# First four qkv tiles of each batch projected in the preceding batch's expert stage; row maxima from the sixth FFN step

### What is the reference?

```python
def reference(x, ...):                       # x: (4, 1024, 256), float32
    xn = layernorm(x)
    # branch 1: attention and experts
    h = rmsnorm(xn, attn_norm_w)
    q, k, v = h @ w_q, h @ w_k, h @ w_v      # 16 query heads, 4 kv heads, 16 wide
    q, k = apply_rope(q), apply_rope(k)
    attn = softmax(causal(q @ k.T / 4))
    x1 = xn + (attn @ v) @ w_o
    hm = rmsnorm(x1, moe_norm_w)
    scores = softmax(hm @ gate_w)            # top 2 of 8 experts, weights rescaled
    moe = sum over the top 2 of score * ((silu(hm @ w1[e]) * (hm @ w3[e])) @ w2[e])
    s = x1 + moe
    # branch 2: FFN, inner width 704
    f = ((silu((xn @ gate_w2.T) * gate_s) * ((xn @ up_w.T) * up_s)) @ down_w.T) * down_s
    return x + s * silu(f)
```

### What was edited?

The first four tiles of qkv (`AHEAD = 4`) of batch b + 1 are projected in the expert stage of batch b, beside experts 12, 13 and 15 and behind them, and the first pair is rotated beside expert 14. For batch 0 the four projections and the rotation of the first pair stand in the weight loading. In the FFN stage each turning of parts comes one step earlier, and steps j = 0 and 1 project tiles 4 to 7. Row maxima start in step 5 instead of 6, and the six of a step stand one at a time: one ahead of each half of the up product and of the down product, the remaining two behind the down product, where before two stood ahead of the up product and two ahead of each half of the down product. Setup on GpSimd is reordered a little, and the transposes of batch 0's second chunk go to other banks.

```diff
-    (11, "b"): [("xt", 1)], (12, "b"): [("norm", 1)], (13, "b"): [("xt", 2)], (14, "a"): [("finish", 0, 0)],
-    (14, "b"): [("xt", 3)], (15, "a"): [("finish", 0, 1)],
+    (11, "b"): [("xt", 1)], (12, "b"): [("norm", 1), ("qkv", 0)], (13, "a"): [("qkv", 1)], (13, "b"): [("xt", 2)],
+    (14, "a"): [("finish", 0, 0), ("rope", 0)], (14, "b"): [("xt", 3)], (15, "a"): [("finish", 0, 1)],
+    (15, "b"): [("qkv", 2)],
 }
-EARLY_FROM, EARLY = 6, 6
+BEHIND_EXPERTS = [("qkv", 3)]
+EARLY_FROM, EARLY = 5, 6
+AHEAD = 4
...
+        def qkv_bank(i):
+            return ps_spare[:, 1 if i < AHEAD else 0, :]
...
     # GpSimd, ahead of batch 0
+            pool.wait_ge(small_in, 16 * 7)
+            for i in range(AHEAD):
+                rope(0, i)
             pool.wait_ge(w_lo_done, len(staged))
...
     # ScalarE, ahead of batch 0
             high(1)
-            take_norm(-1, 2, 0)
-            take_norm(-1, 3, 1)
-            for n in range(2, len(staged)):
+            act.wait_ge(gmul_done.sem, gmul_done.at(0, 0))
+            take_qkv(0, 0)
+            take_norm(-1, 2)
+            take_norm(-1, 3)
+            high(2)
+            take_qkv(0, 1)
+            high(3)
+            take_qkv(0, 2)
+            take_qkv(0, 3)
+            for n in range(4, len(staged)):
                 high(n)
...
     # VectorE, ahead of batch 0, behind the low halves of the FFN weights and ahead of the flag
                     nc.vector.reduce_max(low_max[:, 3:4], low_max[:, 0:3], AX_X).then_inc(ffn_low_max, 1)
+                    dve.wait_ge(small_in, 16 * 7)
+                    rope(0, 0)
...
     # VectorE, FFN stage
                 for j in range(CHUNKS * FM):
+                    if 2 * j < TILES:
+                        part_rest(2 * j)
                     if 1 <= j <= TILES // 2:
-                        part_rest(2 * j - 2)
-                    if 2 <= j <= TILES // 2 + 1:
-                        part_low(2 * j - 3)
-                    if 2 * j < TILES:
-                        rope(2 * j)
-                    for s in early[j][0]:
+                        part_low(2 * j - 1)
+                    if 2 * j + 2 < TILES:
+                        rope(b, 2 * j + 2)
+                    for s in early[j][:2]:
                         spare_step(s)
...
     # TensorE, ahead of batch 0
-            for q in range(NORM_JOBS):
-                if q >= 2:
-                    pe.wait_ge(xlo_done.sem, q - 1)
-                turn_norm(-1, q, q % 2)
+            for q in range(KD):
+                turn_norm(-1, q)
+            pe.wait_ge(w_lo_done, 1)
+            project(0, 0)
+            for q in range(KD, NORM_JOBS):
+                turn_norm(-1, q)
+            for i in range(1, AHEAD):
+                project(0, i)
...
     # TensorE, FFN stage
                     for k in range(KD):
-                        for s in between[2 * k:2 * k + 2] if k < KD - 1 else between[2 * k:]:
+                        for s in between[k:k + 1]:
                             spare_step(s)
                         ins = three(ps_acc[:, k, :], fdown, hd, lambda a, _: a[:, m, k * P:(k + 1) * P],
                                     lambda a, _: a[:, j % 2, :], [0], first=(m == 0), last=(m == FM - 1),
                                     without="a" if whole else None)
                     ins.then_inc(fd_ps.sem, 1)
-
-                project(0)
-                project(1)
+                    for s in between[KD:]:
+                        spare_step(s)
...
-                    if 1 <= j <= TILES // 2:
-                        turn_parts(2 * j - 2)
-                    if 2 * j + 2 < TILES:
-                        project(2 * j + 2)
-                    for s in early[j][0]:
+                    if 2 * j < TILES:
+                        turn_parts(2 * j)
+                    if 2 * j + AHEAD < TILES:
+                        project(b, 2 * j + AHEAD)
+                    for s in early[j][:1]:
                         spare_step(s)
...
-                    three(ps_main[:, 2 + j % 2, :], fup, xnT, w_of, x_of, range(KD),
-                          without="a" if whole else None).then_inc(fu_ps.sem, 1)
+                    for k in range(KD):
+                        for s in early[j][1:2] if k else []:
+                            spare_step(s)
+                        ins = three(ps_main[:, 2 + j % 2, :], fup, xnT, w_of, x_of, [k], first=(k == 0),
+                                    last=(k == KD - 1), without="a" if whole else None)
+                    ins.then_inc(fu_ps.sem, 1)
...
     # TensorE, expert stage, end
                 down2(N_EX - 2)
+                pe_side(BEHIND_EXPERTS)
                 pe_side([("finish", CHUNKS - 1, u) for u in range(2)])
                 down2(N_EX - 1)
```

More of the change, by code:

```diff
@@ L148, in early_steps @@
     part = lead[EARLY * (j - EARLY_FROM):EARLY * (j - EARLY_FROM + 1)] if j >= EARLY_FROM else []
-    return part[:2], part[2:]
+    return part
 def micro_steps(steps):
@@ L200, in build @@
     early = [early_steps(plan, j) for j in range(CHUNKS * FM)]
-    late = plan[sum(len(a) + len(b) for a, b in early):-1]
+    late = plan[sum(len(e) for e in early):-1]
     last_turn = plan[-1]
@@ L462, in blocks, with norm_bank @@
                     t[:, NH * HD:QK].rearrange("p (a r h) -> p a r h", a=1, r=HD))
+        def qkv_bank(i):
+            return ps_spare[:, 1 if i < AHEAD else 0, :]
+        def norm_bank(b, q):
+            return ps_spare[:, 1, :] if b >= 0 else ps_spare[:, q, :] if q < KD else ps_acc[:, q - KD, :]
         def gate_bank(c, u):
@@ L646, in factors @@
                     .then_inc(ratt_done.sem, 1)
-            for c in range(CHUNKS):
-                factors(-1, c, link)
             nc.gpsimd.memset(identb[:, :], 0.0).then_inc(out_sem.sem, 1)
@@ L652, in _ @@
             nc.gpsimd.memset(vt[:, :, :, :], 1.0).then_inc(gmul_done.sem, 1)
+            for c in range(CHUNKS):
+                factors(-1, c, link)
             nc.gpsimd.memset(cT[:, :, :], 0.0)
@@ L664, in _, with rope @@
                            allow_small_or_imprecise_dtypes=True).then_inc(consts, 1)
+            def rope(b, i):
+                pool.wait_ge(qkv_out.sem, qkv_out.at(b, i + 1))
+                if i >= 2:
+                    pool.wait_ge(rope_done.sem, rope_done.at(b, i - 1))
+                cos = cos_t[:, i, :].rearrange("p (a r h) -> p a r h", a=1, h=1)
+                for o, s in zip(blocks(ra[:, i % 2, :]), blocks(qk[:, i % 4, :])):
+                    last = nc.gpsimd.tensor_tensor(o, s, cos.to_broadcast(list(o.shape)), ALU.mult)
+                last.then_inc(ra_done.sem, 1)
+            pool.wait_ge(small_in, 16 * 7)
+            for i in range(AHEAD):
+                rope(0, i)
             pool.wait_ge(w_lo_done, len(staged))
-            pool.wait_ge(small_in, 16 * 7)
             def body(b):
@@ L676, in link @@
                     wait_apart(pool, pchain, b * PCHAIN + k[0])
[L678 to L685, removed]
                 def pool_side(steps):
@@ L699, in pool_side @@
                             factors(b, at[0], link)
+                        elif kind == "qkv" and b + 1 < B:
+                            rope(b + 1, at[0])
                 def max_parts(s):
@@ L724, in ones_below_k @@
                     ready = sum(s[0] == "max" and s[3] == len(units[s[2]]) - 1 for j in range(TILES)
-                                for s in early[j][0] + early[j][1])
+                                for s in early[j])
                     if ready:
@@ L730, in ones_below_k @@
                     pool.wait_ge(ones_done, 1)
-                rope(0)
-                rope(1)
                 for j in range(CHUNKS * FM):
-                    for i in (2 * j + 2, 2 * j + 3):
+                    for i in (2 * j + AHEAD, 2 * j + AHEAD + 1):
                         if i < TILES:
-                            rope(i)
+                            rope(b, i)
                     if b == 0 and j == TILES:
@@ L744, in body @@
                                             ALU.subtract).then_inc(flo_done.sem, 1)
-                    for s in early[j][0] + early[j][1]:
+                    for s in early[j]:
                         max_parts(s)
@@ L766, in body @@
                     pool_side(BESIDE_EXPERTS.get((n, "b"), []))
+                pool_side(BEHIND_EXPERTS)
                 assert k[0] == PCHAIN, k[0]
@@ L773, in _, with take_norm @@
         def _(act):
-            def take_norm(b, q, bank):
+            def take_norm(b, q):
                 c, k = divmod(q, KD)
                 act.wait_ge(xt_ps.sem, xt_ps.at(b, q + 1))
-                nc.scalar.activation(xnT[0][:, k, c * CH:(c + 1) * CH], ps_spare[:, bank, :], ACT.Copy)\
+                nc.scalar.activation(xnT[0][:, k, c * CH:(c + 1) * CH], norm_bank(b, q), ACT.Copy)\
                     .then_inc(xhi_done.sem, 1)
@@ L787, in high, with take_qkv @@
                 last.then_inc(w_hi_done, 1)
+            def take_qkv(b, i):
```

(133 more changed lines are left out.)

### Where does the old version spend its time?

One profiled execution on the slowest core, in us unless ns is written; L12 is line 12 of the kernel. 1 busy time (PEld: TensorE's weight loads), 2 busy tenths in 40 slices (PEclk: granted clock), 3 DMA queues, 4 the chain that ended last, 5 costly groups with the idle time before them and its releaser, 6 DMA issues.

```text
span 1174.2 us, 18673 instructions
## 1 busy us (share of the span) xinstructions
PE 1051.0 (90%) x6624; PEld 631.6 (54%) x6624; DVE 824.9 (70%) x2036; ACT 582.7 (50%) x905; POOL 373.5 (32%) x696
## 2 busy tenths in 40 slices
PE   1588999999998999899998999999999889999997
PEld 1465343368875434337886533335888543333786
DVE  6668888455676888835767788855577688883565
ACT  4453665644353465572335266564335346657242
POOL 6234422132443331223434332212254233112342
PEclk9999999999999999999999999999999999999999
DMA  7275000000119000000025600000011910000002
GB/s 197 67 81 56 2 3 1 20 19 1 57 62 120 9 2 2 1 20 18 18 90 67 70 2 2 2 19 19 1 54 54 116 22 2 2 1 20 19 19 72
DMA packets 49920, 41.30 MB, mean 35 GB/s; under 512 B 9825, under 2 KB 49313, under 8 KB 49825
## 3 DMA queue, kind: packets, MB, share of 16 engines
q1 hardware_dynamic: 49824, 40.08, 19.1%
HBM read 19.74 MB, written 4.19 MB: 20 GB/s over the span
## 4 chain that ended last, share of the span: by engine, by line
PE 60%; DVE 22%; issue 5%; ACT 5%; DMA 3%; SPq 3%; POOL 2%; DVEq 0%; ACTq 0%
PE ps_main L1304 18%; PE ps_acc L1304 10%; PE ps_acc L1564 8%; PE ps_spare L1366 8%; PE ps_main L1538 6%; DVE ps_spare L1078 5%; DVE mxa L1081 5%; PE ps_spare L1304 3%; ACT pexp L910 3%; DMA qs<-qkT 2%; DVE sgf L1124 2%; PE ps_spare L1388 1%; SPq L584 1%; PE ps_spare L1598 1%; SPq L586 1%
## 5 line engine op out<-in xcount | busy, mean ns | idle before, releaser
L910 ACT ACTIVATE pexp<-ps_main 128x1024 f32<-128x1024 f32 (+3 forms) x384 | 293.3, 809 | 172.9 <-PE ps_main L1538 170.6
L1366 PE MATMUL ps_spare<-ks,qs 96*128 96x512 bf16 (+3 forms) x768 | 223.9, 331 | 41.1 <-DVE mxa L1081 12.0
L1081 DVE TENSOR_REDUCE mxa<-ps_spare 128x1 f32<-128x512 f32 (+2 forms) x304 | 198.6, 686 | 56.1 <-PE ps_spare L1370 27.2
L756 POOL TENSOR_SCALAR_AFFINE_SELECT pexp<-pexp 128x256 f32<-128x256 f32 x256 | 103.0, 410 | 355.9 <-ACT pexp L910 353.9
L1366 PEld LDWEIGHTS ps_spare<-ks,qs 96*128 96x128 bf16 x768 | 70.8, 97 | 221.1 <-DVE mxa L1081 77.0
L1538 PE MATMUL ps_main<-qs,ks 99*128 99x512 bf16 (+3 forms) x768 | 175.4, 327 | 5.0 <-ACT pexp L910 4.6
L1078 DVE CUSTOM_DVE_ANT_0 ps_spare<-ps_spare,causal 128x384 f32<-128x384 f32 (+1 forms) x256 | 156.3, 641 | 22.0 <-PE ps_spare L1366 20.5
L1564 PE MATMUL ps_acc<-pexp,vt 128*32 128x512 f32 (+3 forms) x1536 | 163.3, 498 | 1.0 <-POOL pexp L756 0.8
L764 POOL TENSOR_TENSOR gu_lo<-sgm,gu_hi 128x512 fp32r<-128x512 f32 x64 | 83.0, 1297 | 202.2 <-ACT gu_hi L929 202.2
L929 ACT ACTIVATE gu_hi<-sgm 128x512 fp32r<-128x512 f32 x64 | 40.5, 632 | 167.2 <-DVE sgm L1285 167.2
L1538 PEld LDWEIGHTS ps_main<-qs,ks 99*128 99x128 bf16 x768 | 65.6, 98 | 69.9 <-ACT pexp L910 33.7
(11 more groups left out here) (220 smaller groups left out, 2126.4 us busy)
## 6 DMA issues: line engine op xcount, KB each, us to landing
xr<-in_L_attn_x_dram SPq DMA_DIRECT2D x100, 128.0 KB, 2.2
qs<-qkT SPq DMA_DIRECT2D x96, 128.0 KB, 7.9
out_dram<-x SPq DMA_DIRECT2D x16, 256.0 KB, 2.3
ks<-qkT SPq DMA_DIRECT2D x48, 64.0 KB, 6.5
stage_w<-in_L_attn_w_dram SPq DMA_DIRECT2D x4, 512.0 KB, 4.9
stage_w<-in_L_attn_w_dram SPq DMA_DIRECT2D x1, 1024.0 KB, 5.8
stage_w<-in_L_ffn_gate_w_dram SPq DMA_DIRECT2D x1, 704.0 KB, 6.0
stage_w<-in_L_ffn_up_w_dram SPq DMA_DIRECT2D x1, 704.0 KB, 7.4
```

Of the source, the lines that this page charges most:

```text
L756: nc.gpsimd.affine_select(out=v, in_=v, compare_op=ALU.is_ge, fill=0.0, base=0, pattern=[[0, 2], [1, P]], channel_multiplier=-1)\
L910: nc.scalar.activation(pexp[:, n % 4, :, 0:w], ps_main[:, 2 * pr:2 * pr + 2, 0:w], ACT.Exp, scale=SCALE).then_inc(exp_done.sem, 1)
L1081: last = nc.vector.reduce_max(dst, ps_spare[:, bank_of(s), 0:nj * kn].rearrange("p (j n) -> p j n", j=nj), AX_X)
L1366: ins = nc.tensor.matmul(o, qs[0:SROWS, c, g * GH + j, (qt - c * CT) * P:(qt - c * CT + 1) * P], ks[0:SROWS, g, k0:k0 + kn], start=True, s ...
```

### How fast was the old version?

| | before |
|---|---|
| time, median of 3 runs | 1176.9 us (1174.96 to 1177.34) |
| the profiled execution's own time | 1175.91 us |
| its span in the profile | 1174.2 us |
| PE (TensorE) busy | 1051.0 us, 90% |
| DVE (VectorE) busy | 824.9 us, 70% |
| ACT (ScalarE) busy | 582.7 us, 50% |
| POOL (GpSimd) busy | 373.5 us, 32% |

### Did it help?

Run time went up by 1.4%.

| | before | after |
|---|---|---|
| median | 1177.05 us (1174.96 to 1177.34, 4 runs) | 1193.65 us (1191.17 to 1195.06, 4 runs) |
| ratio to before | | 1.0143, 95% interval 1.0122 to 1.0163 |
| span of the profiled execution | 1174.2 us | 1193.3 us |

A forecast was written before the change was run, and what follows sets the result against it. The prediction took TensorE to bound the expert stage and chains to set the FFN stage. It summed 1176.9 - 7 (batch 0) - 1 (batches 1 to 3 together) = 1169 us, range 1158 to 1178.

The forecast's parts named there:

- I leave this part at 35 us: First row maximum to first score, batches 1 to 3: seven FFN steps hold all 41 leading steps, about 5.0 us each; 35 us unchanged.
- 0.3 us each: Batches 1 to 3: almost nothing gained per batch once the four projections are paid for, about 1 us together.
- VectorE has room for one rotated pair there: Expert stage: VectorE can take the rotation of one pair of the next batch's tiles; no time added for it.
- the strongest way to slower: Late expert stage: rotation, evictions and shared bank stall TensorE 3 us more per batch; batch 0 gains only 5; 1179.7 us; slower 0.13.
- The price of the four projections: Full expert stage: four projections of 1.07 us each enter it unhidden, 4.3 us.
- Batch 0's gain of 7 us: Batch 0: projections run during weight loading; FFN begins some 3 us later, first residual at about 47.5 us; 7 us gained, no price.
- I take 4.5 us off the first part: First projection to first row maximum, 35.2 us in batch 1: an FFN step less about 1 us for VectorE finishing the preceding batch.
- the second part: The stretch from first row maximum to first score, 35.2 us in batch 1 before, forecast to stay at 35 us.

### Why was the prediction wrong?

The prediction was 1169 us, range 1158 to 1178, faster; measured were 1193.65 us, 1.43% slower.

The main cause: the change took the filling away from the handover between FFN and attention. Before, five leading steps, row maxima most of them, ran bare behind the FFN, and they were not idle cost, as they looked. While TensorE ran them, ScalarE evicted the last down product (1.27 us), loaded the exponential table (1.28 us) and was ready for the first scores. With all 41 leading steps (those ahead of the first score) inside the FFN, TensorE waits 2.1 us for the first exponential, and behind that wait its granted clock drops to the lower level for part of the time, 0.67 to 0.83 in the mean of the next 10 us. That lengthens the attention stage by 3.2 to 4.4 us in every batch. It is 14.5 us of the 33.0 us that the profiled execution lost in places, against 13.8 us won in others. With five maxima in a step instead of six, so that six steps stay behind the FFN, the attention stage returned to 125.7 us in all four batches and the kernel to 1180.6 us. With seven in a step of the old kernel, so that none stayed, the old kernel lost 24.8 us, 11.3 of them in its attention stages (the rest mainly in a longer FFN).

Point by point:

- "I leave this part at 35 us", from the first maximum to the first score: it came to 36.5 us, and to 37.8 where the clock fell. The size was nearly right, and a step did shrink, from 5.36 to 5.05 us. What it left out is a wait of 1.1 us at the end of this part, for GpSimd's last low half. The step that failed is the boundary drawn at the first score: the sum ended there, the attention stage behind it was put at no change, and the five bare steps were counted as time that the FFN steps could take over. What they hid was on the other side of that line.
- Batches 1 to 3 were to gain 0.3 us each. From first expert product to first expert product they took 8.2, 4.9 and 6.7 us longer.
- "VectorE has room for one rotated pair there": by busy time it has, but the place mattered. The pair stood ahead of expert 14's multiplications and made TensorE wait 1.9 us for the last low half of the normalised rows; in two of three batches the clock fell as well, 1.6 us more. With the rotation behind expert 15's multiplications the stage took 88.2 us instead of 90.1 to 91.7 and the kernel 1183.35 us. The prediction named this as the strongest way to slower, at 3 us per batch, and that came: 1.9 to 3.5 us, 8.8 us in three batches. It was the second loss and not the largest, so that the 1179.7 us named for it (its own terms add up to 1179.9) fell short as well.
- The price of the four projections, 4.3 us per expert stage: right, about 4.1 us (88.2 us with the rotation moved, against 84.0 to 84.4 us up to the first projection in the kernel before).
- Batch 0's gain of 7 us, with the flag some 3 us later: nearly right. The flag came 3.3 us later and the first residual, the step in which VectorE splits the first turned tiles, 6.9 us earlier; the first row maximum came 6.4 us earlier.
- "I take 4.5 us off the first part" of batches 1 to 3, from the first projection to the first row maximum: right in kind and somewhat low. This part took 35.3 to 35.5 us before; without the projections in front, from the first gate product to the first maximum, it took 29.5 to 30.1 us. So 5.3 to 6.0 us were won. The price of the projections and the second part, 1.4 to 2.7 us longer, used that up: even with both losses taken away batches 1 to 3 gained nothing.
- The clock stood in no term of the sum. In the profile before it is 1.00 in nearly every stretch, and a sum of waits then leaves out that a wait of TensorE can cost a second time, behind it.

With five maxima in a step and the rotation moved, the kernel took 1172.61 us, ratio 0.9977 (0.9959 to 0.9994), 3 us faster than the kernel before. Of the forecast mechanism batch 0's part is therefore there: 5.9 us by its first expert product. Batches 1 to 3 still lost 2.4 us together in that kernel. How much of the fall of the clock could be had back without removing the waits was not tried.

### What carries over to other kernels?

Before bare work at the border of two stages is moved into a stage, look at what the other engines do beside it: the last eviction, a table load, the first exponential. If those form a chain, the bare work is its cover: here the kernel with bare steps left there was the faster one, by 13 us. A side job in an engine's order should be put where that engine idles (VectorE idled 6.5 us behind the last expert's multiplications in the changed kernel, and 2.9 us were left there with the rotation moved in), not where its busy share has room, and a wait of the engine that sets the time should be priced with the clock it may lose behind it.

### What did the runs show of the hardware?

- A wait of about 2 us on TensorE could cost clock, but not each time: the same attention stage took 127.98 us with the clock kept at 1.00 in its first 10 us, 129.28 us with 0.83 and 130.14 us with 0.67, in three batches of one execution. Without bare steps at the border the clock fell in 9 of 12 batches (the changed kernel, the one with the rotation moved, and the old kernel with seven maxima in a step). Behind the wait of 1.9 us in the expert stage it fell in 2 of 6.
- Behind waits for the stacking transfer it fell in some batches too (a mean of 0.95 to 0.96 over 38 us, which lengthened that stretch by 1.3 to 1.6 us), and in others it did not: in the changed kernel it fell in batch 1, behind 2.0 us of such a wait, and stayed at 1.00 in batch 0, behind 2.4 us.
- The table load took 1.28 us, and the next activation started 0.02 us behind it. The Trainium skill, in "ScalarE: Activation LUTs", "What ACT_TABLE_LOAD costs", puts a switch of tables at 2.66 us, of which 1.28 are the load and the rest a drain. The trace has the load at that figure; neither ahead of it (0.02 us) nor behind it is a drain seen here:

```profile
401.27 1.26 ACT L852 ACTIVATE gsil<-ps_acc,down_s 128x512 f32<-128x512 f32 x2 [2.63 <-PE ps_acc L1327]
402.55 1.28 ACT L833 ACT_TABLE_LOAD   x1
403.85 0.20 ACT L833 ACTIVATE unread<-half_neg 128x1 f32<-128x1 f32 x1
```
